# Masked attention in a chain of eight sublayers: pieces stored once by batch, loads and later stores inside the attention's block, values between the first maxima

## What was changed

Each of the three pieces of queries and keys is stored once, by batch (48 stores of 128 KB in all); a quad's load makes the copies by reading the same piece several times (seven transfers to a quad in place of three). The loads and turns of weights, the row normalisation, the masking, the projection and the split stand in one block and go batch by batch, queries and keys in turn, over two buffers of pieces. SP stores the queries, GpSimd the keys. Within that block SP also loads the first two quads; the stores of batches 2 and 3 and all other loads are issued from the attention's block. The values are projected in the attention's block, a tile after every two of the first 32 maxima, in the banks of the scores; ScalarE copies them, and the first scores wait for all 16 copies. Several buffers share memory: the masked context with the values, the attention's output with the turned rows.

```diff
-def attend_heads(k, name, pairs, q_rows, k_rows, V, O, woT, bo, mask_row=None):
+def attend_heads(k, name, QA, KA, load_quad, later_rows, store_k_rows, rows_stored, loaded, V, WvT, O, woT, bo, ob, OT):
...
         @block.sync
         def _(sp):
-            for Q in range(8):
-                load_quad(sp, Q)
             for Q in range(NQ):
                 sp.wait_ge(shift_ready, 2 * (Q + 1))
                 for n in range(2):
                     sp.dma_start(QA[SR + n:SR + n + 1, Q // 4 % 2, Q % 4 * HQ:(Q % 4 + 1) * HQ, :],
                                  mp[:, Q % 2, n, :]).then_inc(shift_in[Q % 4], 16)
+                later_rows(sp, Q)
+                if Q == 3:
+                    for b in (2, 3):
+                        rows_stored(sp, b)
                 if Q >= 3 and Q + 5 < NQ:
                     sp.wait_ge(st_done, 8 * (Q - 2))
                     load_quad(sp, Q + 5)
 
         @block.gpsimd
         def _(pool):
-            pool.memset(ones[:], 1.0).then_inc(ones_made, 1)
-            pool.memset(V[:, :, :, HD:W17], 1.0).then_inc(ones_made, 1)
-            pool.wait_ge(ones_made, 2)
-
-            everywhere = lambda rows: ones[0:rows, :].unsqueeze(1).broadcast_to([rows, 2 * H, S])
-            pool.dma_start(KA[SR:R, :, :, :].rearrange("p b h t -> p (b h) t"), everywhere(2)).then_inc(ones_in, 16)
-            if mask_row is not None:
-                pool.dma_start(QA[PR:SR, :, :, :].rearrange("p b h t -> p (b h) t"), everywhere(1)).then_inc(ones_in, 16)
+            for b in (2, 3):
+                store_k_rows(pool, b)
             pool.tensor_tensor(k.X[:], k.X[:], bo[:].unsqueeze(1).broadcast_to([P, NT, D]), ALU.add).then_inc(biased, 1)
 
...
             if n >= 2:
                 pe.wait_ge(exp_done, n - 1)
+            else:
+                pe.wait_ge(v_kept, NT)
             for kc in range(2):
                 ins = pe.matmul(pst[:, n % 2, kc * S:(kc + 1) * S],
                                 KA[0:R, b % 2, h, (2 * p + kc) * P:(2 * p + kc + 1) * P],
...
             for Q in range(LEAD):
                 for n in range(16):
                     pe_max(pe, Q, n)
+                    if n % 2:
+                        value_tile(pe, (Q * 16 + n) // 2, WvT, pst, v_made, v_kept, k.CTXT)
...
+        def act_values(act, t):
+            act.wait_ge(v_made, t + 1)
+            act.copy(V[:, t, :, 0:HD], pst[:, t % 2, 0:D].rearrange("p (h e) -> p h e", h=H)).then_inc(v_kept, 1)
+
...
         @block.scalar
         def _(act):
             act.preload_act_table(ACT.Exp)
+            for t in range(NT):
+                act_values(act, t)
             for Q in range(NQ):
                 for j in range(HQ - 1):
                     act_exp(act, Q, 0, j)
...
-    PAIRS = [(0, 0), (0, 1), (0, 2), (1, 0), (1, 1), (2, 0)]
-    qd = nc.dram_tensor("m_q_rows", (len(PAIRS), HD, H, N), BF16, kind="Internal").ap()
-    kd = nc.dram_tensor("m_k_rows", (len(PAIRS), HD, H, N), BF16, kind="Internal").ap()
+    qd = nc.dram_tensor("m_q_rows", (PIECES, HD, B, H, S), BF16, kind="Internal").ap()
+    kd = nc.dram_tensor("m_k_rows", (PIECES, HD, B, H, S), BF16, kind="Internal").ap()
...
+        O = k.XNT[:].rearrange("p c n -> p (c n)").rearrange("p (t d) -> p t d", d=D)
+        pieces = k.sbuf("m_pieces", [P, 2, 2, PIECES, NC, GN], BF16, es)
...
+        def load_quad(sp, Q):
+            b, heads = Q // 4, slice(Q % 4 * HQ, (Q % 4 + 1) * HQ)
+            piece_rows = lambda rows, p: rows[p, :, b, heads, :].rearrange("d h n -> d (h n)").unsqueeze(0)
+            flat = lambda dst: dst.rearrange("p h n -> p (h n)")
+            arrived = loaded[Q % 8]
+            for first, count, p in ((0, 3, 0), (3, 2, 1), (5, 1, 2)):
+                rows = slice(first * HD, (first + count) * HD)
+                sp.dma_start(flat(QA[rows, b % 2, heads, :]),
+                             piece_rows(qd, p).broadcast_to([count, HD, HQ * S])).then_inc(arrived, 16)
+                sp.dma_start(flat(KA[rows, b % 2, heads, :]),
+                             kd[0:count, :, b, heads, :].rearrange("r d h n -> (r d) (h n)")).then_inc(arrived, 16)
+            sp.dma_start(KA[PR:SR, b % 2, heads, :],
+                         mask_row[:, b, :].unsqueeze(1).broadcast_to([1, HQ, S])).then_inc(arrived, 16)
+
+        def store_rows(eng, which, b, stored):
+            eng.wait_ge(split, 4 * b + 2 * which + 2)
+            for c in range(NC):
+                for p in range(PIECES):
+                    dst = (qd, kd)[which][p, :, b, c * P // HD:(c + 1) * P // HD, :].rearrange("d h n -> h d n")
+                    eng.dma_start(dst, pieces[:, which, b % 2, p, c, :]).then_inc(stored[b], 16)
+
+        def rows_stored(sp, b):
+            sp.wait_ge(k_stored[b], 16 * NC * PIECES)
+            sp.wait_ge(q_stored[b], 16 * NC * PIECES)
+
+        STEPS = 2 * NC * NG
+        where = lambda n: (n // NC % 2, n % NC, n // (2 * NC))
...
-            pieces = k.sbuf("m_pieces", [P, PIECES, 2, NC, N], BF16, inner)
+            kept_ctx = V[:].rearrange("p t h e -> p (t h e)")[:, 0:NC * N].rearrange("p (c n) -> p c n", c=NC)
...
             @block.sync
             def _(sp):
-                sp.dma_start(mask[:], mask_v.partition_broadcast(P)).then_inc(mask_in, 16)
-                for which, dst in ((0, qd), (1, kd)):
-                    for c in range(NC):
-                        for half in range(2):
-                            tokens = slice(half * N // 2, (half + 1) * N // 2)
-                            sp.wait_ge(split, (which * NC + c) * NG + (half + 1) * NG // 2)
-                            store_rows(sp, dst, PAIRS, which, c, tokens,
-                                       lambda n: pieces[:, n, which, c, tokens], stored)
-                sp.wait_ge(stored, 16 * 2 * NC * 2 * len(PAIRS))
+                for n, w in enumerate(names):
+                    sp.dma_start(W[w][:], inp["L2_xattn_" + w].rearrange("(j p) d -> p j d", p=P)).then_inc(w_in[n], 16)
+                    if n == 1:
+                        sp.dma_start(mask[:], mask_v.partition_broadcast(P)).then_inc(mask_in, 16)
+                sp.dma_start(bo[:], inp["L2_xattn_bo"].rearrange("(a d) -> a d", a=1).partition_broadcast(P)
+                             ).then_inc(bo_in, 16)
+                store_rows(sp, 0, 0, q_stored)
+                rows_stored(sp, 0)
+                sp.wait_ge(row_ready, 1)
+                load_quad(sp, 0)
+                store_rows(sp, 0, 1, q_stored)
+                load_quad(sp, 1)
+                sp.wait_ge(bo_in, 16)
+                sp.wait_ge(ones_in, 32)
 
             @block.gpsimd
             def _(pool):
-                pool.wait_ge(keep_ready, 1)
-                for g in range(NG):
-                    cols = slice(g * GN, (g + 1) * GN)
-                    pool.tensor_tensor(kept_ctx[:, 0, cols], k.CTXT[:, 0, cols], keep[:, cols],
-                                       ALU.mult).then_inc(masked, 1)
-
...
+            def pe_project(pe, n):
+                which, c, b = where(n)
+                cols = slice(b * GN, (b + 1) * GN)
+                pe.wait_ge(w_kept, which + 1)
                 if n >= 4:
                     pe.wait_ge(rest_made, n - 3)
+                if not which:
+                    pe.wait_ge(xn_copied, NC * (b + 1))
+                else:
+                    pe.wait_ge(masked, NC * (b + 1))
                 for d in range(NC):
-                    ins = pe.matmul(ps[:, n % 4, :], WT[w][:, d, c * P:(c + 1) * P],
-                                    src[:, d, g * GN:(g + 1) * GN], start=d == 0, stop=d == NC - 1)
+                    ins = pe.matmul(ps[:, n % 4, :], WT[names[which]][:, d, c * P:(c + 1) * P],
+                                    (k.XNT, kept_ctx)[which][:, d, cols], start=d == 0, stop=d == NC - 1)
                 ins.then_inc(made, 1)
 
             @block.tensor
             def _(pe):
-
-                for n in range(STEPS // 2):
-                    project(pe, n)
-                for t in range(NT // 2):
-                    value_tile(pe, t, WT["Wv"], pvv, v_made, v_kept, k.CTXT)
-                pe.wait_ge(masked, NG + 1)
-                for n in range(STEPS // 2, STEPS):
-                    project(pe, n)
-                for t in range(NT // 2, NT):
-                    value_tile(pe, t, WT["Wv"], pvv, v_made, v_kept, k.CTXT)
+                pe_weight(pe, 0)
+                pe_weight(pe, 1)
+                pe_rows(pe, 0)
+                for n in range(STEPS):
+                    pe_project(pe, n)
+                    if n in (1, 3, 5):
+                        pe_rows(pe, (n + 1) // 2)
+                    if n in (7, 9):
+                        pe_weight(pe, (n - 3) // 2)
+
...
+                act.activation(root, var, ACT.Sqrt).then_inc(root_ready, 1)
+                act_weight(act, 0)
+                act_weight(act, 1)
+                act_rows(act, 0)
                 for n in range(STEPS):
-                    which, c, g = where(n)
```

(134 more changed lines are left out.)

64 lines of the change are left out of this document (30 added, 34 removed).

## The program it belongs to

```python
def _L2_xattn_ref(values, keys, query, mask, Wq, Wk, Wv, Wo, bo):
    ...
    v = _split_heads(values @ Wv.T)
    k = _split_heads(keys @ Wk.T)
    q = _split_heads(query @ Wq.T)
    energy = jnp.einsum('bhqd,bhkd->bhqk', q, k)
    energy = jnp.where(mask == 0, jnp.float32(1e-20), energy)
    attention = jax.nn.softmax(energy / jnp.sqrt(jnp.float32(HEAD_DIM)), axis=3)
    out = jnp.einsum('bhqk,bhkd->bhqd', attention, v)
    out = out.transpose(0, 2, 1, 3).reshape(B, Sq, E)
    return out @ Wo.T + bo
...
x = x + _L2_xattn_ref(ctx_1024, ctx_1024, _layernorm(x, axis=-1), mask_Bx1x1xS2_ik0, ...)
```

## The kernel as it stood

| what | value |
|---|---|
| time, median of 3 | 2134.78 us (2130.63 to 2135.03) |
| the profiled execution's own time | 2131.66 us |
| its span in the trace | 2129.9 us |
| TensorE matmuls busy | 1630.7 us (77%) |
| VectorE busy | 1083.9 us (51%) |
| ScalarE busy | 685.6 us (32%) |
| GpSimd busy | 403.1 us (19%) |
| mean granted TensorE clock | 0.874 |

### One profiled run, no edit

One profiled execution on the slowest core, in us unless ns is written; L12 is line 12 of the kernel. 1 busy time (PEld: TensorE's weight loads), 2 busy tenths in 40 slices (PEclk: granted clock), 3 DMA queues, 4 the chain that ended last, 5 costly groups with the idle time before them and its releaser, 6 DMA issues. The chain is left out here.

```text
span 2129.9 us, 23941 instructions
## 1 busy us (share of the span) xinstructions
PE 1630.7 (77%) x8035; PEld 999.1 (47%) x8036; DVE 1083.9 (51%) x1962; ACT 685.6 (32%) x1177; POOL 403.1 (19%) x418
## 2 busy tenths in 40 slices
PE   5999188778895389998563999957998744069997
PEld 4998147632232346665330222334565533046665
DVE  5988673589982611113544888734223474821111
ACT  1111240327772632222240666534222221012221
POOL 3542400230000054112312000000000620023332
PEclk8999589879897589999885999989999975579999
DMA  3000100000003411111247121020000306014441
GB/s 102 1 2 1 42 0 23 1 1 1 1 1 122 163 45 45 46 45 47 92 171 186 31 61 31 2 55 0 1 0 0 114 10 178 0 25 116 116 118 20
DMA packets 107035, 107.39 MB, mean 50 GB/s; under 512 B 35424, under 2 KB 88480, under 8 KB 106688
## 3 DMA queue, kind: packets, MB, share of 16 engines
q1 hardware_dynamic: 97168, 88.27, 13.9%
q0 software_dynamic: 9776, 17.93, 3.8%
HBM read 77.58 MB, written 28.31 MB: 50 GB/s over the span
## 5 line engine op out<-in xcount | busy, mean ns | idle before, releaser
L922 ACT ACTIVATE m_PT<-m_pst 128x1024 f32<-128x1024 f32 x128 | 127.8, 1023 | 120.8 <-PE m_pst L863 120.8
L947 DVE TENSOR_REDUCE m_m<-m_ring 128x1 f32<-128x512 f32 x256 | 157.1, 680 | 14.4 <-PE m_ring L816 12.1
L1194 ACT ACTIVATE r_PT<-r_pst 128x512 f32<-128x512 f32 x256 | 136.1, 605 | 66.4 <-PE r_pst L1142 66.3
L1218 DVE TENSOR_REDUCE r_mx<-r_ring 128x2 f32<-128x1024 f32 x128 | 151.6, 1217 | 11.3 <-PE r_ring L1096 8.8
L816 PE MATMUL m_ring<-m_KA,m_QA 97*128 97x512 bf16 x256 | 94.7, 419 | 53.2 <-DMA m_QA<-m_ones 43.4
L3199 DVE TENSOR_TENSOR ee_y<-ee_py,e_b 128x256 f32<-128x256 f32 x32 | 13.6, 424 | 218.4 <-PE ee_py L3141 218.4
L2338 DVE TENSOR_TENSOR ce_av<-ce_gl,ce_pu 128x512 f32<-128x512 f32 x40 | 27.5, 687 | 181.6 <-ACT ce_gl L2306 181.6
L3131 PE MATMUL ee_ps<-ee_xgT,e_W 128*128 128x512 f32 x256 | 113.8, 603 | 0.9 <-ACT ee_xgT L3169 0.9
L3141 PE MATMUL ee_py<-e_W,ee_hid 128*128 128x256 f32 x512 | 112.6, 381 | 1.2 <-ACT ee_hid L3177 0.8
L3141 PEld LDWEIGHTS ee_py<-e_W,ee_hid 128*128 128x128 f32 x512 | 96.6, 190 | 16.4 <-issue 1.8
L2708 POOL COPY s_qT<-XNT 128x256 f32 x16 | 6.4, 397 | 513.8 <-DMA s_beta<-in_L_xattn_beta_dram 513.8
(11 more groups left out here) (682 smaller groups left out, 3368.6 us busy)
## 6 DMA issues: line engine op xcount, KB each, us to landing
e_W<-in_L_ffn_W_dram SPq DMA_DIRECT2D x16, 1024.0 KB, 9.7
m_q_rows<-m_pieces SPq DMA_DIRECT2D x24, 256.0 KB
m_k_rows<-m_pieces SPq DMA_DIRECT2D x24, 256.0 KB
m_QA<-m_q_rows SPq DMA_DIRECT2D x16, 384.0 KB
m_KA<-m_k_rows SPq DMA_DIRECT2D x16, 384.0 KB
c_results_by_slot<-ce_ys SPq DMA_DIRECT2D x40, 128.0 KB, 1.7
c_Wg<-in_L_ffn_Wg_dram SPq DMA_DIRECT2D x1, 4096.0 KB, 13.8
c_Wu<-in_L_ffn_Wu_dram SPq DMA_DIRECT2D x1, 4096.0 KB, 24.4
```

The source lines that it names most:

```text
L922: act.activation(PT[:, p, j, :, :].rearrange("p a s -> p (a s)"), pst[:, n % 2, :], ACT.Exp, scale=0.25).then_inc(exp_done, 1)
L947: v.tensor_reduce(m[:, Q % 2, n % 4, n // 4:n // 4 + 1], bank(at), AX.X, ALU.max).then_inc(ring_free, 1)
L1194: act.activation(PT[:, kc, j, :], pst[:, n % 3, :], ACT.Exp, scale=0.25).then_inc(exp_done, 1)
L1218: v.tensor_reduce(mx[:, Q % 2, qt, 2 * pair:2 * pair + 2], ring[:, at % 2, :, :], AX.X, ALU.max).then_inc(place_free, 1)
```

## Expected

The prediction took the drain of the stores to bound the stretch before the attention. The first maximum 50 us earlier, less 9 us for value matmuls, gave some 41 us: 2093 us, between 2079 and 2109 us.

## Timing with the edit

Faster: a run takes 1.8% less time than it did.

The changed kernel takes 2095.03 us (median of 4, 2093.02 to 2096.9) where the kernel before takes 2134.8 us (median of 4); the ratio is 0.9821, with a 95% interval of 0.9803 to 0.9839. That is some 38 to 40 us less. The profiled execution has a span of 2093.7 us.

A forecast was written before the change was run, and what follows sets the result against it.

The forecast's parts named there:

- The main cause: Before the attention: the drain of the stores bounds this stretch; without it the first maximum starts near 1097 us, 50 us earlier.
- Half the bytes: Stores ahead of the attention: 3 copies stored instead of 6, half the bytes, leaving the split on the path.
- The split's start: Split into pieces: first subtraction at about 1056 us instead of 1066.09, as the block of weight loads and its barrier go.
- The waits for buffers of pieces: In the split: waits for piece buffers, batch 3 needing the store of batch 1, add some 10 us.
- The term for the values: Among the first maxima: 14.7 us of value matmuls, a tile for every two maxima, give back 9 us at a low clock.
- everything behind the first score: Rest of the program: stays as it was; GpSimd's bias addition and a warmer TensorE should about cancel.
- The other side: Split held as long as the drain, lead some 25 us longer at low clock: about 2145 us; slower by over 0.2%: 0.04.

## Afterwards

### Why the prediction was right, and which terms of it were not

**The main cause.** The prediction was that the drain of the stores (the wait until all 48 have landed) bounds the stretch before the attention, and that without it the first maximum starts 50 us earlier. That held: it started at 1100.3 us in place of 1147.3, 47.0 us earlier, and the kernel took 2095.0 us where 2093 had been forecast (before: 2134.8). The split ended at about the same time in both, 1100.0 us against 1098.9; what went is the stretch behind it, 48.4 us of drain and first loads before, 0.3 us after. The change takes these off the path in two ways. By its arrangement: batch after batch, the first two batches' stores and the first loads beside the split, the other stores behind the attention's start. With that alone, six copies still being stored, the ratio to before was 0.9876 and the first maximum came at 1113.7 us. And by bytes: with the pieces stored once in the blocks of before, and the loads paced as in the change, the ratio was 0.9889 and the first maximum came at 1123.9 us. Together they make 0.9821. Putting only the stores of batches 2 and 3 back ahead of the attention cost half a percent (0.9873).

**Half the bytes are not a gain by themselves.** The prediction named them first among what shortens the stretch, and said nothing of the form of the loads that make up for them. Alone, with the loads of the change and all eight quads (four heads each) loaded ahead of the first shift rows (the negated maxima), they gained nothing: 1.0012 (0.9997 to 1.0026). The drain ended 25 us earlier, and TensorE then waited 26.1 us for shift rows of 4 KB that SP issued behind 56 loads. With the loads of this form, the pacing in the change, two quads and then two more behind each shift, is a necessary part of it.

**The split's start** was put at 1056 us and came at 1059.2: VectorE waited 6.9 us for the mask, which landed 10.2 us after its issue among the weights' loads, and 4.8 us after it in the kernel before, where it was loaded alone. **The waits for buffers of pieces** were put at some 10 us and measured 10.45. These two make the 47 of the forecast 50.

**The term for the values was mis-sized, and its cause was wrong.** It was 9 us for value matmuls between the first maxima at a low clock. The lead, from the first maximum to the first score, grew by 4.8 us only, and with the values left out altogether it was still 27.6 us of 29.1 (in one execution): they made it 1.5 us longer. What ended the lead was the third quad's load, for which TensorE waited 2.7 us with values and 3.2 us without. With the query loads cut by copy that wait was gone, and the lead took 25.4 us with the values, against 24.3 before without them. The prediction added 9 of the 14.7 us of value matmuls to the lead, as if TensorE had no idle time in it. But in the lead before, TensorE's weight loads waited 13.4 us for VectorE's reductions, so there was room. And the matmuls changed the clock: over the lead it was 0.50 before and again with the values left out, behind 43.4 and 11.7 us of idle TensorE, and 0.90 with the values, behind 11.9.

**A term was missing.** The prediction let everything behind the first score stay as it was. It grew by 5.2 us (253.8 to 259.0), because the scores of the first quads waited for shift rows, 4.2 us in two places, with loads and stores ahead of them in SP's queue; from 1173 to 1190 us, behind the second wait, the mean granted clock was 0.82. With the shift rows issued by GpSimd these waits were gone, the stretch took 254.2 us, and the kernel took 0.9786 of before. Not all of that ratio is these waits, since the lead was 1.6 us shorter too. That the sum came out near is partly luck: 9 us were set for the lead and nothing for what follows it, and 4.8 and 5.2 make the 10 us that were given back.

**Why those loads hold everything up.** A query load reads one piece three times or twice in a single transfer, with the copies outermost. With one transfer for each copy instead, ten in place of seven to a quad and the same bytes, the changed kernel took 2081.3 us, ratio 0.9769, with no wait for a load or a shift row; the halved stores alone went from 1.0012 to 0.9917. More transfers made it faster, so neither their number nor the bytes were the limit, but the form. The Trainium skill, "DMA: Bandwidth & Descriptors", section "Why a DMA increments its semaphore by 16 and not by 1", states that a transfer is spread over the largest number of engines up to 16 that divides the slowest dimension of both sides, which would be 3 and 2 here, and the lowest-numbered ones. The trace agrees as far as it goes: the engines were busy 36.3% of the stretch, with SP held up, where 96-row loads kept them at 98.9%, and with one transfer for each copy their share rose from 0.39 to 0.61. Which engines worked is not shown by any row here. The shift rows came late in two ways. Those of the third quad were ready at 1143.1 us, and SP, busy with six stores, issued them at 1150.3. Those of the fourth were ready at 1156.9 us and issued, behind loads, from 1160.1 to 1161.3, and the scores that need them started only 11.7 us later. Whether the second kind comes from sharing a few engines with the query loads stays open.

**The other side**, a split held as long as the drain and a lead at the low clock throughout, did not come: the split waited 10.45 us for buffers, and the mean clock over the lead was 0.90.

### What to carry to other kernels

Halving what is stored was worth nothing here while the loads that make up for it lost their rate: read the load side's rate and the engines' share together, and where the share is low while the queue is full, look at the outermost dimension of the transfer. Small transfers that the critical engine waits for are worth another queue than the bulk's: here that took 4.2 us of waits away. Work added to an engine that waits for another one can cost far less than its own time: 16 tiles of value matmuls, 14.7 us of TensorE before, made the lead 1.5 us longer here. And when a stage in front is shortened, look at the transfers right behind it: the maxima now waited 2.7 us for the third quad's load and the scores 4.2 us for shift rows, and neither had waited for them before.

### What the runs showed of the hardware that was not expected

- Loads of the same 6 MB ran at 207 GB/s as 96-row transfers in runs of 1 KB, and at 106 GB/s as seven transfers a quad in runs of 4 KB with repeated reads among them, although the packets were larger (2.9 KB against 1.0 in the mean, from bytes and packets of the queue) and the engines' share was 36.3%, not 98.9%.
- Twice as many stored bytes beside the attention delayed nothing there: with six copies stored the first maxima and scores waited for no load and no shift row, while with three copies and the repeated reads they waited 2.7 and 4.2 us.
- The granted clock of the lead went with the matmuls in it and not with the idle time ahead of it: with a value tile after every two maxima it was 0.90 behind 11.9 us of idle TensorE and again 0.90 behind 27.0, and with the maxima alone 0.50 behind 11.7 us, 17.2 and 43.4.
